# One decoder layer on one core: VectorE splits the last four output weight parts, and the root of the squares comes ahead of masks and memory rows

## What was changed

GpSimd no longer makes the low parts 4 to 7 of the output weights during the last two slots. VectorE makes them, after its last slot and ahead of everything else of the second stage. VectorE then takes the root of the squares at once; the masks and the memory rows' low part come after the statistics of tile 0. TensorE sums the squares of the last batch entry one quarter of the projection earlier. SyncE loads input tiles 4 to 7 after the heads of the next tile rather than before the loop, and waits for the stored heads of the last batch entries after issuing one more load of heads.

```diff
@@ gpsimd (first stage)
-            if n == LAST - 1:
-                for q in range(4, PARTS - 1):
-                    w_out_lo(q)
...
-            if n == LAST:
-                w_out_lo(PARTS - 1)
@@ first stage, for VectorE
+    def w_out_rest(v):
+        v.wait_ge(s_wlo, 4)
+        for q in range(4, PARTS):
+            part_ = slice(q * CH, (q + 1) * CH)
+            v.wait_ge(s_whi, q + 1)
+            v.tensor_tensor(early.wo[1][:, part_, :], raw_out[:, part_, :], early.wo[0][:, part_, :].bitcast(F32),
+                            ALU.subtract).then_inc(s_wlo, 1)
@@ sync (second stage)
-        early.wait_stored(sp, B - 2)
-        for m in range(4, SLOTS):
-            early.load_x(sp, m)
-        early.wait_stored(sp, B - 1)
         for n in STEPS:
...
                 if (n, q) == (-3, 0):
+                    early.wait_stored(sp, B - 2)
+                    early.wait_stored(sp, B - 1)
                     load_weights("u", upT, s_uT)
+                if (n, q) == (-3, 3):
+                    for m in range(4, SLOTS):
+                        early.load_x(sp, m)
@@ tensor (second stage)
                 project(n + 3, 1)
+            if n + 3 == 0:
+                early.sum_squares(pe)
...
                 project(n + 3, 2)
-            if n + 3 == 0:
-                early.sum_squares(pe)
@@ vector (second stage)
+        early.w_out_rest(v)
         attention_over(v)
-        masks()
-        mem_lo_of(0, 0)
-        mem_lo_of(0, 1)
         early.root_of_squares(v)
...
                 norm2_stats(n + 2)
+            if n + 2 == 0:
+                masks()
+                mem_lo_of(0, 0)
+                mem_lo_of(0, 1)
```

More of the change, by code:

```diff
@@ L1100, in root_of_squares @@
         st.wait(v)
-    early.wait_stored, early.load_x, early.load_og, early.root_of_squares = (wait_stored, load_tile, load_heads,
-                                                                             root_of_squares)
+    early.wait_stored, early.load_x, early.load_og = wait_stored, load_tile, load_heads
+    early.root_of_squares, early.w_out_rest = root_of_squares, w_out_rest
     programs = Shared()
```

## What the kernel has to compute

```python
x = x + lightning_attn(layernorm(x), slope, w_qkv, w_gate, w_out, norm_w)
#   out = norm_w * (out * rsqrt(mean(out * out, -1) + 1e-6));  (gate * out) @ w_out.T
x = x + xattn(layernorm(x), ctx, mask)
#   softmax(where(mask, h @ ctx.T / sqrt(D), -1e30)) @ ctx
x = x + ffn(layernorm(x), w_gate, w_up, w_down, up_index, down_index)
```

## Where the time went without the edit

| | before |
|---|---|
| time, median of 3 runs | 2634.5 us (2634.27 to 2636.68) |
| profiled execution: its time | 2635.24 us |
| profiled execution: its span | 2633.5 us |
| mean granted TensorE clock | 0.995 of full speed |
| TensorE matmuls, busy | 2592.7 us, 98% of the span |
| VectorE, busy | 2103.1 us, 80% |
| ScalarE, busy | 1087.0 us, 41% |
| GpSimd, busy | 704.4 us, 27% |
| DMA, mean | 141 GB/s |

### Its profile

How to read it: one execution, slowest core, us unless ns; L and a number is a source line. 1 busy time by engine, 2 the same in 40 slices (tenths; PEclk the granted TensorE clock), 3 DMA queues, 4 the chain that set the end, 5 groups by cost and what they waited for, 6 DMA issues and landing times. The chain is left out here.

```text
span 2633.5 us, 40074 instructions
## 1 busy us (share of the span) xinstructions
PE 2592.7 (98%) x14271; PEld 2174.6 (83%) x14271; DVE 2103.1 (80%) x3870; ACT 1087.0 (41%) x1848; POOL 704.4 (27%) x1034
## 2 busy tenths in 40 slices
PE   9999999999999999999999999999989999999995
PEld 8888888888888888888888888888877676767762
DVE  8887887877787788778777988776657888888887
ACT  5444322433343343334334343433224555555553
POOL 3112101311131131114111321311123444444444
PEclk9999999999999999999999999999999999999998
DMA  6653323343353334434344634342256556556642
GB/s 224 241 192 128 129 98 130 117 141 111 110 167 126 106 111 149 146 105 144 105 135 130 160 124 127 135 172 97 96 207 197 158 153 171 151 162 168 163 109 56
DMA packets 200917, 372.06 MB, mean 141 GB/s; under 512 B 97168, under 2 KB 100112, under 8 KB 192016
## 3 DMA queue, kind: packets, MB, share of 16 engines
q1 hardware_dynamic: 117024, 340.78, 38.9%
q10 hardware_dynamic: 81360, 20.07, 4.4%
q0 software_dynamic: 2336, 8.65, 1.0%
HBM read 252.80 MB, written 96.61 MB: 133 GB/s over the span
## 5 line engine op out<-in xcount | busy, mean ns | idle before, releaser
L746 PE MATMUL bank<-attention_xT,attention_w_hi 128*128 128x512 f32 x3064 | 952.0, 392 | 0.5 <-DVE attention_shared L947 0.5
L746 PEld LDWEIGHTS bank<-attention_xT,attention_w_hi 128*128 128x128 f32 x3064 | 566.0, 188 | 111.2 <-issue 0.6
L746 PE MATMUL bank<-attention_xT,attention_w_lo 128*128 128x512 f32 x1532 | 597.2, 390 | 0.0
L553 POOL TENSOR_TENSOR attention_sq_sum<-attention_sq_sum,attention_sq 128x512 f32<-128x512 f32 x120 | 192.1, 1601 | 1058.9 <-ACT attention_sq L707 1058.7
L755 PE MATMUL bank<-attention_w_hi,attention_xT 128*128 128x256 f32 x2048 | 379.7, 286 | 1.0 <-DMA attention_xT<-normed_turned 0.8
L746 PEld LDWEIGHTS bank<-attention_xT,attention_w_lo 128*128 128x128 f32 x1532 | 287.5, 188 | 61.7
L755 PEld LDWEIGHTS bank<-attention_w_hi,attention_xT 128*128 128x128 f32 x2048 | 317.9, 192 | 1.7 <-issue 1.7
L1037 DVE TENSOR_TENSOR attention_sf<-bank,attention_dcy 128x512 f32<-128x512 f32 (+1 forms) x256 | 147.6, 618 | 178.9 <-PE bank L828 178.7
L755 PE MATMUL bank<-attention_w_lo,attention_xT 128*128 128x256 f32 x1024 | 289.5, 283 | 0.0
L1431 PE MATMUL bank<-finish_w_out_hi,finish_og 128*128 128x512 f32 x824 | 282.4, 407 | 0.2
L668 ACT CAST attention_sh<-attention_sf 128x384 fp32r<-128x384 f32 (+1 forms) x384 | 185.4, 547 | 121.3 <-DVE attention_sf L1037 121.3
(11 more groups left out here) (218 smaller groups left out, 4942.8 us busy)
## 6 DMA issues: line engine op xcount, KB each, us to landing
attention_xT<-normed_turned SPq DMA_DIRECT2D x62, 2048.0 KB, 8.7
gated_heads<-attention_og_out SPq DMA_DIRECT2D x64, 1024.0 KB, 7.9
finish_og<-gated_heads SPq DMA_DIRECT2D x103, 512.0 KB, 3.9
finish_og_last<-gated_heads SPq DMA_DIRECT2D x25, 512.0 KB, 4.0
normed_turned<-attention_shared SPq DMA_DIRECT2D x24, 512.0 KB, 3.9
attention_shared<-in_w_head SPq DMA_DIRECT2D x16, 512.0 KB, 8.2
finish_x<-in_x SPq DMA_DIRECT2D x32, 256.0 KB, 4.2
out<-finish_x SPq DMA_DIRECT2D x32, 256.0 KB, 4.2
```

The source lines that it names most:

```text
L553: g.tensor_tensor(sq_sum[:, col_b], sq_sum[:, col_b], sq[:, :], ALU.add).then_inc(s_acc, 1)
L746: mm = pe.matmul(dst[:, :], part[a][w][:, k, col:col + P], xT[i][:, b, k, :], start=(k == 0 and s == 0), stop=(k == KD - 1 and s == 2))
```

## Timing with the edit

The kernel needs nearly the same time, 0.16% less.

| | before | changed |
|---|---|---|
| time, median of 20 runs each | 2636.07 us | 2631.49 us (2629.5 to 2634.5) |
| ratio to before, 95% interval | | 0.9984 (0.9978 to 0.9990) |
| span of the profiled execution | 2633.5 us | 2629.9 us |

The change makes the kernel faster by 0.16%, about 4.2 us of 2636 (2.6 to 5.8 by the interval; the medians differ by 4.6 us).

A forecast was written before the change was run, and what follows sets the result against it. TensorE was taken to bound the kernel, with its standstills near the stage boundary, about 1930 to 1980 us, deciding. Terms -2.4 - 5.4 - 1 + 1, about -7.8 us, gave 2626.7 us, range 2622.5 to 2631.5; faster 0.70, same 0.26, slower 0.04.

The forecast's parts named there:

- The gap before the last head's scores: End of the first stage: with GpSimd free of weight parts, TensorE's 2.42 us standstill before those scores goes, -2.4 us.
- The earlier root: Start of the second stage: root right after VectorE's four splits, TensorE restarts near 1957.5 to 1958 us, -5.4 us.
- the first two terms: Boundary between the stages: the gap before the last head's scores, -2.4 us, and the earlier root, -5.4 us.
- The clock after that wait: After the wait for tile 0's sum: granted clock 0.88 over 16 us, worth about 1.9 us; some returns, -1 us.
- What the busy DMA engines take back: Start of the second stage, DMA engines 97% busy: heads and weights asked for 5 us earlier may not land earlier, +1 us.
- strongest other way: From 1964 to 2000 us transfers set the pace; TensorE waits for heads and weights, gives back 5.4 us, near 2632 us.
- the input tiles behind the heads: SyncE's loads in the second stage: moving four input tiles behind the heads helps a little; no size given.

## Afterwards

### Why the prediction had the mechanism and missed the size

The kernel became 0.16% faster (ratio 0.9984, 0.9978 to 0.9990), about 4.2 us. The prediction was a gain of 7.8 us, as the sum of four terms. Three of them came true, one of them larger than forecast; the fourth was mis-sized and turned the balance. The lead below is how much earlier TensorE starts the same instruction than in the kernel before, read from the traces.

- **The gap before the last head's scores, forecast -2.4 us: right.** VectorE's query split had taken 2.83 us while GpSimd ran a weight split, and takes 0.69 us without it. The cast of the keys, which the prediction did not name, had been held up as well: 1.86 us beside GpSimd's next part, 0.43 us without. The 2.42 us of idle TensorE are gone, and tile 0's projection starts 2.1 us earlier in the trace (1942.80 against 1944.88). The gap can cost more than it lasts: in a trace of the old kernel with only a weight load moved, the same 2.42 us were followed by a granted clock of 0.50, and the last scores took 1.4 us longer. The Trainium skill, on the page "SBUF — State Buffer", section "Who interferes with whom", says that a VectorE instruction with two SBUF inputs contends with a GpSimd instruction that reads SBUF. The trace agrees: the first of the four splits on VectorE, beside GpSimd's addition, took 2.31 us, where the median of the four is 1.21 us.
- **The earlier root, forecast -5.4 us: right.** With the splits, and then the root, ahead of masks and memory rows, TensorE's wait for tile 0's sum fell from 6.37 to 1.00 us. TensorE restarted 7.45 us earlier by the first two terms together (forecast 7.8).
- **The clock after that wait, forecast -1 us: right in kind, too small.** The granted clock from 1964 to 1980 us rose from 0.88 to 1.00. The first quarter of tile 1's projection took 2.80 us instead of 4.96, so this gave 2.2 us, and the lead was 9.63 us at the scores of tile 0.
- **What the busy DMA engines take back, forecast +1 us: this is the step that failed.** It cost 6.4 us. The first transpose of quantised rows, the DMA that turns tile 0's rows for the gate product, was issued 9.50 us earlier and landed 9.4 us after its issue instead of 5.0, so TensorE stood for 4.79 us before the first gate product (0.38 us before the change). During that wait the granted clock fell to the lower of its two levels, 1.2 GHz (0.50 from 1991 to 1992 us), and the mean from 1980 to 2000 us was 0.83: from the first gate product to the next took 6.51 us instead of 4.47. The lead went from 9.49 to 5.09 by the wait and to 3.06 by the clock, and the profiled span ended 3.6 us earlier.

The main cause of the small gain is thus the late transpose behind the down weights. It is shown by moving these alone: with the 1408 KB of down weights and 256 KB of scales loaded after the transpose, and nothing else altered, it landed in 3.6 us, TensorE did not wait, the clock stayed at 1.00, and the kernel took 2624.83 us, ratio 0.9956 (0.9942 to 0.9970) to the kernel before. The same move in the kernel before gave 0.9998 (0.9989 to 1.0007): it is worth something only to a kernel that arrives early. With the split on VectorE as the only part of the change, the kernel reached 2631.97 us, ratio 0.9984 (0.9975 to 0.9993). So the rest of the change, which took the 5.4 us out of the wait for the root, showed no net gain: its lead was given back at the transpose.

The prediction's strongest other way, that transfers set the pace after 1964 us, was the right one to fear, and its time, near 2632 us, is what came; but it named the wrong transfers. From 1925 to 2060 us TensorE did not wait for gated heads or weights in the changed kernel; it waited for the small transpose (0.13 MB on its queue) beside them. The forecast of 2626.7 us and its chance of 0.70 rested on a price of 1 us for what the DMA engines take back.

Open: whether SyncE's new order costs or saves. The prediction expected the input tiles behind the heads to help a little. With the old order in the changed kernel the ratio was 0.9974 (0.9964 to 0.9984), which overlaps with the changed kernel's, and its median was 2.3 us lower. Also open is what held the transpose's first packets back until after 1986 us, when with the down weights moved they ran from 1984 us on, and how the delay divides: the down weights and scales had landed by 1989.2 us, and the last packets of the transpose ran beside other loads.

### What to carry to other kernels

When a wait is removed in front of a stretch whose DMA engines are 97% busy, the bytes do not shrink with it: list the transfers that TensorE will need there, the small late ones above all (a transpose of fresh data), and ask what bulk load was issued just ahead of them. Loads that are not needed for several tiles belong behind the first such transfer; here the down weights were first read at 2041.6 us, and that one move turned 0.16% into 0.44%. And where the clock falls during a wait of TensorE, count the wait twice, once for itself and once for the clock after it: 4.4 us and 2.0 us here.

### What the runs showed of the hardware

- How long the transpose takes depends on what else is in flight: the median of all 32 was 2.4 us from issue to landing, most of them in stretches with the DMA engines half to two thirds busy (0.52 from 2000 to 2060 us, 0.68 to 2100 us); the first one took 3.6 us with the down weights moved behind it, 5.0 us in the kernel before and 9.4 us in the changed kernel.
- The Trainium skill, on the page "DMA: Bandwidth & Descriptors", section "Queues, rings and completion order", says that each DMA engine goes round-robin between the queues that have work, packet by packet. From 1988 to 1990 us the counts fit this: 318 packets of the transpose beside 315 of SyncE's queue. From 1984 to 1986 us, after the issue, the trace shows none of the transpose beside 83 large ones of SyncE's queue, so the profile does not show the turns there.
- TensorE stood for 4.79 us from 1988 us on, and the granted clock was 1.00 until 1990 us, 0.53 in the next microsecond and 0.50 after it; the wait of 6.37 us in the kernel before lowered it too (0.50 from 1962 to 1966 us). The gap of 2.42 us in the first stage went either way: the next matmuls over 512 columns took 0.39 us in the trace of the kernel before, and 0.63 us in the trace of the same kernel with its down weights later.
